# Self-attention with a group norm over found partners: five tiles of eight in high and low parts, and a later hand-over between engines

**Profile.** One profiled execution on the slowest core, in us unless ns is written; L12 is line 12 of the kernel. 1 busy time (PEld: TensorE's weight loads), 2 busy tenths in 40 slices (PEclk: granted clock), 3 DMA queues, 4 the chain that ended last, 5 costly groups with the idle time before them and its releaser, 6 DMA issues.

```text
span 211.8 us, 2308 instructions
## 1 busy us (share of the span) xinstructions
PE 187.0 (88%) x727; PEld 115.9 (55%) x727; DVE 174.3 (82%) x317; ACT 144.4 (68%) x256; POOL 34.4 (16%) x39
## 2 busy tenths in 40 slices
PE   7599979999999999999999999999999999983100
PEld 2454546465765676566756675667566756371000
DVE  6678989979898889989898989888988898766650
ACT  2548976799379955995599658985799378740320
POOL 0200210034003400160007000520034001001400
PEclk9969999999999999999999999999999999996555
DMA  5880000000000000000000000000000000000198
GB/s 209 315 330 0 0 3 0 3 0 0 0 3 0 0 0 0 0 3 2 0 0 2 0 0 3 0 0 0 0 3 2 0 0 0 0 3 2 57 400 335
DMA packets 2892, 8.87 MB, mean 42 GB/s; under 512 B 320, under 2 KB 448, under 8 KB 2880
## 3 DMA queue, kind: packets, MB, share of 16 engines
q1 hardware_dynamic: 2304, 7.34, 9.0%
q10 hardware_dynamic: 576, 1.38, 1.7%
HBM read 4.52 MB, written 4.19 MB: 41 GB/s over the span
## 4 chain that ended last, share of the span: by engine, by line
PE 73%; DVE 11%; ACT 6%; issue 5%; POOL 1%; DVEq 0%; ACTq 0%; POOLq 0%
PE o_ps L602 40%; PE s_ps L583 12%; PE w_ps L572 7%; PE w_ps L577 6%; PE w_ps L617 3%; PE w_ps L611 2%; DVE nmax L376 2%; ACT probs L292 2%; PE o_ps L569 2%; DVE y_all L562 1%; DVE probs_low L390 1%; DVE g_parts L399 1%; DVE y_all L414 1%; ACT probs_high L298 1%; ACT fg_neg L285 1%
## 5 line engine op out<-in xcount | busy, mean ns | idle before, releaser
L292 ACT ACTIVATE probs<-s_ps,nmax 128x1024 f32<-128x1024 f32 x64 | 71.0, 1109 | 40.4 <-DVE nmax L376 40.2
L602 PE MATMUL o_ps<-probs,vnorm 128*128 128x512 f32 x192 | 89.9, 592 | 0.5 <-DVE y_all L414 0.5
L376 DVE TENSOR_REDUCE nmax<-s_ps 128x1 f32<-128x1024 f32 x64 | 78.0, 1220 | 12.8 <-PE s_ps L583 12.3
L583 PE MATMUL s_ps<-g_parts,f_parts 128*128 128x512 f32 x128 | 52.0, 489 | 3.8 <-DVE g_parts L399 2.2
L602 PEld LDWEIGHTS o_ps<-probs,vnorm 128*128 128x128 f32 x192 | 35.7, 189 | 28.0 <-issue 22.8
L240 POOL TENSOR_TENSOR f_parts<-fg,fg_neg 64x512 fp32r<-64x512 f32 x14 | 24.0, 1715 | 122.2 <-ACT fg_neg L285 122.2
L583 PEld LDWEIGHTS s_ps<-g_parts,f_parts 128*128 128x128 f32 x128 | 21.4, 191 | 20.1 <-issue 15.1
L390 DVE TENSOR_TENSOR probs_low<-probs,probs_high 128x1024 fp32r<-128x1024 f32 x16 | 19.5, 1220 | 1.4 <-ACT probs_high L298 1.3
L309 ACT ACTIVATE vnorm<-values,rinv 128x128 f32<-128x128 f32 x48 | 18.8, 392 | 0.0
L577 PEld LDWEIGHTS w_ps<-wd,x_all 128*128 128x128 f32 x112 | 14.7, 192 | 6.7 <-issue 6.7
L399 DVE TENSOR_TENSOR g_parts<-fg,fg_neg 64x512 fp32r<-64x512 f32 x16 | 14.0, 872 | 4.9 <-ACT fg_neg L285 4.1
(11 more groups left out here) (90 smaller groups left out, 169.2 us busy)
## 6 DMA issues: line engine op xcount, KB each, us to landing
x_all<-x_dram SPq DMA_DIRECT2D x7, 512.0 KB, 6.1
out_dram<-y_all SPq DMA_DIRECT2D x5, 512.0 KB, 5.8
out_dram<-y_all ACTq DMA_DIRECT2D x2, 512.0 KB, 4.1
x_all<-x_dram SPq DMA_DIRECT2D x2, 256.0 KB, 3.7
out_dram<-y_all SPq DMA_DIRECT2D x2, 256.0 KB, 2.2
wd<-wide_dram ACTq DMA_DIRECT2D x1, 256.0 KB, 4.3
wd<-wide_dram ACTq DMA_DIRECT2D x1, 66.5 KB, 3.4
```

Of the source, the lines that this page charges most:

```text
L292: nc.scalar.activation(probs[t][:, :], s_ps[t % 2][:, :], ACT.Exp, bias=nmax[:, t:t + 1], accum_out=rsum[:, t:t + 1]).then_inc(exp_done, 1)
L376: nc.vector.reduce_max(nmax[:, t:t + 1], s_ps[t % 2][:, :], AX_X, negate=True).then_inc(max_ready, 1)
L583: last = nc.tensor.matmul(s_ps[t % 2][:, h], f_parts[par][:, t * P:(t + 1) * P], g_parts[par][:, h], start=True, stop=True)
L602: last = nc.tensor.matmul(o_ps[:, halves[h]], weights[:, :], rows[:, halves[h]], start=(t == 0 and n == 0), stop=(t == T - 1 and n == len( ...
```

**Timings so far.**

| | before |
|---|---|
| time, median of 3 (lowest, highest) | 213.56 us (213.44, 213.78) |
| profiled execution: its time, its span | 213.6 us, 211.8 us |
| TensorE matmul busy | 187.0 us (88%) |
| VectorE busy | 174.3 us (82%) |
| ScalarE busy | 144.4 us (68%) |
| GpSimd busy | 34.4 us (16%) |
| chain that ended last | PE 73%, DVE 11%, ACT 6%, issue 5%, POOL 1% |

**Reference program.**

```python
x_f = einsum('oc,bcn->bon', Wf, xf) + bf     # 16 x 1024 for each image
x_g = einsum('oc,bcn->bon', Wg, xf) + bg     # 16 x 1024
x_h = einsum('oc,bcn->bon', Wh, xf) + bh     # 128 x 1024, the values
s = einsum('bci,bcj->bij', x_f, x_g)         # 1024 x 1024
beta = softmax(s, axis=-1)
o = einsum('bci,bij->bcj', x_h, beta)
y = x + gamma * o
# second layer
nrm = norm(y, over positions); y_n = y / max(nrm, 1e-12)
cos = einsum('bcn,bdn->cd', y_n, y_n) / B
idx = top_k(-abs(cos).T, 4)                  # per channel: itself left in, three partners
mean, var: of the sums and squares over the channel and its partners, per image
out = gn_gamma * (y - mean) / sqrt(var + 1e-5) + gn_beta
```

**Patch.** Five tiles (1, 2, 4, 5, 7) of the images after the first are in parts, four (0, 2, 4, 7) in the last image, none in the first. The low parts of the probabilities and of the values move from VectorE to GpSimd, the scaling of the values from ScalarE to VectorE, with a sum that nothing reads, and the high values go to ScalarE. Scores run four tiles ahead; the exponential, the high part and the low part of a tile each come a slot after the work before them. The copy of f and g is gone: ScalarE negates from PSUM, one VectorE addition over 128 rows makes the parts of f and g, and a DMA moves those of g to the rows of f. The projection of f and g goes two images ahead. y is written over x. The gram of an image is made and added within the next image's stage.

The diff, cut to its core; most removed lines are left out, they stand in the kernel above.

```diff
 BANK = 512
-AHEAD = 3
-SCALED = 2
-SPLIT = (3, 7)
+AHEAD = 4
+PROBS = 6
+PARTS = 5
 PARTNERS = 3
...
+WHOLE_FIRST = (0, 1, 2, 3, 4, 5, 6, 7)
+WHOLE_LATER = (0, 3, 6)
+WHOLE_LAST = (1, 3, 5, 6)
+SCORED_FIRST = (3, 5, 6, 7, 9, 10, 11, 12)
 def build(nc, x, wide, out):
...
+    TH = T // H
+    L = B - 1
+    TILES = T * B
+    assert C == P and H == 2 and T == 8 and B >= 3
+    def is_split(n):
+        return n % T not in (WHOLE_FIRST if n < T else WHOLE_LATER if n < T * L else WHOLE_LAST)
+    SPLIT_TILES = [n for n in range(TILES) if is_split(n)]
+    split_at = {n: i for i, n in enumerate(SPLIT_TILES)}
+    def scored_by(n):
+        return SCORED_FIRST[max(n, 0)] if n < T else min(n + AHEAD + 1, TILES)
+    def handled(n, lag):
+        if n < T:
+            return range(scored_by(n - 1), scored_by(n))
+        return range(scored_by(max(n - 1 - lag, T - 1)), scored_by(max(n - lag, T - 1)))
+    def due(n, first, later):
+        def through(k):
+            return min(k + (first if k < T else later) + 1, TILES)
+        return range(through(n - 1), through(n))
...
+                for h in range(H):
+                    sp.wait_ge(parts_ready, H * b + h + 1)
+                    sp.dma_start(g_rows[b % 2][f_rows, halves[h]].bitcast(F32),
+                                 fg_parts[b % 2][g_part_rows, halves[h]].bitcast(F32)).then_inc(g_moved[h], 16)
             sp.wait_ge(v_out, 1)
...
+            sp.dma_start(out[0][:, halves[0]], xy[:, 0, halves[0]]).then_inc(stored, 16)
...
+            pool.wait_ge(zeros_set, 2)
+            def low_part(n):
+                i = split_at[n]
+                pool.wait_ge(high_ready, i + 1)
+                nc.gpsimd.tensor_tensor(probs_low[i % PARTS][:, :], probs[n % PROBS][:, :],
+                                        probs_high[i % PARTS][:, :].bitcast(F32),
+                                        ALU.subtract).then_inc(low_ready, 1)
...
+            def low_values(n):
+                t = n % T
+                pool.wait_ge(vn_ready, n + 1)
+                pool.wait_ge(vh_ready, split_at[n] + 1)
+                nc.gpsimd.tensor_tensor(v_low[t][:, :], vnorm[t][:, :], v_high[t][:, :].bitcast(F32),
+                                        ALU.subtract).then_inc(vl_ready, 1)
+            for b in range(B):
+                for t in range(T):
+                    slot = T * b + t
+                    for n in handled(slot, 3):
+                        if is_split(n):
+                            low_part(n)
+                    for n in due(slot, 2, 1):
+                        if is_split(n):
+                            low_values(n)
+                    if b > 0 and t == 3:
+                        invert_norm(b - 1)
...
+            def negate_high(b, h):
                 act.wait_ge(fg_proj, H * b + h + 1)
...
+                if b > 0:
+                    act.wait_ge(parts_ready, H * (b - 1) + h + 1)
+                nc.scalar.activation(fg_neg[:, halves[h]], w_ps[:, halves[h]], ACT.Identity,
+                                     bias=low_bias[:, 0:1], scale=wd[:, NMASK:NMASK + 1]).then_inc(neg_ready, 1)
+            def exp(n):
+                act.wait_ge(max_ready, n + 1)
+                if n >= PROBS:
+                    act.wait_ge(attended, n - PROBS + 1)
+                nc.scalar.activation(probs[n % PROBS][:, :], s_ps[n % 2][:, :], ACT.Exp,
+                                     bias=nmax[:, n % T:n % T + 1],
+                                     accum_out=rsum[:, n % T:n % T + 1]).then_inc(exp_done, 1)
+            def high_part(n):
+                i = split_at[n]
+                act.wait_ge(exp_done, n + 1)
+                if i >= PARTS:
+                    act.wait_ge(attended, SPLIT_TILES[i - PARTS] + 1)
+                nc.scalar.activation(probs_high[i % PARTS][:, :], probs[n % PROBS][:, :],
                                      ACT.Copy).then_inc(high_ready, 1)
...
+            def high_values(n):
+                b, t = divmod(n, T)
+                act.wait_ge(rinv_ready, n + 1)
+                act.wait_ge(v_ready, H * b + t // TH + 1)
+                if b > 0:
+                    act.wait_ge(attended, n - T + 1)
+                nc.scalar.activation(v_high[t][:, :], values[b % 2][:, t, :], ACT.Copy,
+                                     scale=rinv[:, t:t + 1]).then_inc(vh_ready, 1)
...
+            for h in range(H):
+                negate_high(0, h)
+            for n in range(SCORED_FIRST[0]):
+                exp(n)
+            for b in range(B):
                 for t in range(T):
...
+                        exp(n)
+                        if b == 0 and is_split(n):
+                            high_part(n)
+                    if b > 0:
+                        for n in handled(slot, 2):
+                            if is_split(n):
+                                high_part(n)
+                    for n in due(slot, 2, 2):
+                        if is_split(n):
+                            high_values(n)
+                    if b == 0 and t == 0:
+                        negate_high(1, 0)
+                    if b == 0 and t == 1:
+                        negate_high(1, 1)
+                    if t == 7 and b + 2 < B:
+                        negate_high(b + 2, 0)
+                    if t == 0 and 0 < b < L:
+                        negate_high(b + 1, 1)
+                    if t == 2 and b > 0:
                         act.wait_ge(y_ready, H * b)
...
+                        nc.scalar.activation(squares[:, :], xy[:, b - 1, :], ACT.Square,
                                              accum_out=stats[:, b - 1 + B:b + B]).then_inc(sq_ready, 1)
...
+            def row_max(n):
+                dve.wait_ge(scores, n + 1)
+                nc.vector.reduce_max(nmax[:, n % T:n % T + 1], s_ps[n % 2][:, :], AX_X,
+                                     negate=True).then_inc(max_ready, 1)
+            def invert_sum(n):
+                dve.wait_ge(exp_done, n + 1)
+                nc.vector.reciprocal(rinv[:, n % T:n % T + 1], rsum[:, n % T:n % T + 1]).then_inc(rinv_ready, 1)
+            def scale_values(n):
+                b, t = divmod(n, T)
+                dve.wait_ge(rinv_ready, n + 1)
+                dve.wait_ge(v_ready, H * b + t // TH + 1)
+                if b > 0:
+                    dve.wait_ge(attended, n - T + 1)
+                nc.vector.tensor_scalar(vnorm[t][:, :], values[b % 2][:, t, :], rinv[:, t:t + 1], 0.0,
+                                        ALU.mult, ALU.add, accum_out=v_sums[:, t:t + 1]).then_inc(vn_ready, 1)
+            def parts(to, rows, h, done):
+                nc.vector.scalar_tensor_tensor(to, w_ps[rows, halves[h]], wd[rows, BFG:BFG + 1],
+                                               fg_neg[rows, halves[h]].bitcast(F32), ALU.add,
+                                               ALU.add).then_inc(done, 1)
...
+            def make_parts(b, h):
+                dve.wait_ge(neg_ready, H * b + h + 1)
+                parts(fg_parts[b % 2][:, halves[h]], slice(0, P), h, parts_ready)
+            def add_value_bias(b, h, source):
...
+            def residual(b, h):
+                nc.vector.scalar_tensor_tensor(xy[:, b, halves[h]], o_ps[:, halves[h]], wd[:, GAMMA:GAMMA + 1],
+                                               xy[:, b, halves[h]], ALU.mult, ALU.add,
+                                               accum_out=sums[:, h, b:b + 1]).then_inc(y_ready, 1)
...
             nc.vector.memset(warm[:, :], 0.0).then_inc(warm_set, 1)
...
             nc.vector.memset(half_cos[:, :], 0.0).then_inc(gram_added, 1)
             dve.wait_ge(wfg_in, 16)
+            nc.vector.tensor_tensor(low_bias[:, :], wd[:, BFG:BFG + 1], wd[:, NMASK:NMASK + 1],
+                                    ALU.mult).then_inc(bias_ready, 1)
             for h in range(H):
                 dve.wait_ge(neg_ready, h + 1)
...
+                parts(g_rows[0][f_rows, halves[h]], g_part_rows, h, g_head)
                 if h == 0:
...
             dve.wait_ge(const_in, 16)
...
+            add_value_bias(0, 0, o_ps)
+            row_max(0)
+            add_value_bias(0, 1, o_ps)
+            row_max(1)
+            invert_sum(0)
...
+            for b in range(B):
+                for t in range(T):
+                    slot = T * b + t
+                    if t == 0 and b > 0:
+                        dve.wait_ge(attended, T * b)
+                        for h in range(H):
+                            residual(b - 1, h)
+                    if t == 1 and b < L:
+                        make_parts(b + 1, 0)
+                    if t == 2 and b == 0:
+                        make_parts(1, 1)
+                    if t in (2, 3) and 0 < b < L:
+                        add_value_bias(b + 1, t - 2, w_ps)
+                    if t in (3, 4) and b == 0:
+                        add_value_bias(1, t - 3, w_ps)
+                    if t == 5 and b > 0:
+                        dve.wait_ge(yT_high, b)
+                        for h in range(H):
```

(195 more changed lines are left out.)

189 lines of the change are left out of this document (31 added, 158 removed).

**Forecast.** TensorE's issue time was taken to bound the kernel from the second image on; 213.56 - 5.9 - 0.7 + 0.3 + 1.0 - 0.5 - 1.0 = 206.8 us, stated as 206.5, likely 203 to 210.5.

**After the run.** Change in run time: -2.5%.

The changed kernel took 208.18 us (median of 4, 208.05 to 208.72) against 213.61 us before, a ratio of 0.9751 (95% interval 0.9732 to 0.9769): faster by 5.4 us. The profiled execution took 208.72 us, with a span of 206.9 us; the other three had spans of 206.2 to 206.4 us, so the profile shown is the longest of the four.

A forecast was written before the change was run, and what follows sets the result against it.

The forecast's parts named there:

- The direction and the main cause: Middle images: three more tiles in parts each, 0.33 us saved per tile, 5.9 us in all; chance of faster 0.86.
- That the other engines would keep up: Stages of about 21.2 us: VectorE about 19 to 19.5, ScalarE about 18.7, GpSimd about 15.5 us, so all fit.
- The way to slower that was named: Each image's eight VectorE scalings wait some 0.9 us behind GpSimd low parts: VectorE 26 us, kernel about 238; slower overall 0.11.
- The first image and the chain ahead of it: Opening: +0.3 us in the sum for lost tiles in parts, -0.5 us for an addition straight from PSUM.
- the first image's two tiles in parts become whole: First image: losing its two tiles in parts costs nothing to +0.7 us, as TensorE did not bound it throughout.
- Small stalls: Ends of stages, where residual, projections and gram hand one PSUM tile round: 1 us added.
- two further tiles in parts: Last image: two more tiles in parts save 0.7 us.
- The tail: End of kernel: the gram of the last image but one leaves it, with its scaling on VectorE, saving about 1 us.

**Why the prediction was right, and where its terms were off.**

**The direction and the main cause.** The prediction was that TensorE's issue time sets every stage from the second image on, and that a tile taken as three products of float32r parts passes in 1.39 us where a whole float32 tile takes 1.72 us. That is what happened, and it is more than the whole gain: in the profiled executions images 2 to 7 gave 5.58 us, and all the rest together lost 0.68. A middle stage went from 22.20 to 21.20 us, three tiles at 0.33 us, with TensorE busy for all of it in both kernels. With the number of tiles in parts put back to two, and all the rest of the change kept, the stage went back to 22.20 us and the kernel took 215.09 us in place of 208.18, and was no faster than before the change (213.6 us). So the new order of work is not itself a gain in these stages.

**That the other engines would keep up.** VectorE, ScalarE and GpSimd were forecast at about 19 to 19.5, 18.7 and 15.5 us a stage; they measured 18.24, 18.66 and 14.7. The move of the low parts to GpSimd is what makes the room. A low part takes 2.39 us there against 1.22 on VectorE, but GpSimd had 18 us of a stage to spare and VectorE 2.6. With five tiles in parts in the kernel before, low parts on VectorE, VectorE was busy 26.03 us of a 26.30 us stage and the kernel took 246.1 us (one run). What the move is worth by itself, with the rest of the change in place, was not tried.

The Trainium skill, on its page "GPSIMD Engine Reference", section "3.1 Elementwise — side-by-side cycle accounting", gives 4,497 ns for an addition of 2,048 float32 columns on GpSimd, which makes an estimate of 2.25 us for 1,024; the trace has 2.39 us for a subtraction of that size, so it agrees within 6%.

**The way to slower that was named.** The fear was that the eight scalings of an image wait behind GpSimd's low parts, as an addition on VectorE had done in the first image before. It was judged unlikely because each scaling reads one SBUF tensor and also writes a running sum. Right, and it is this form, with its added zero and its sum, that does it: as a plain product single scalings took up to 2.25 us, ending with the low part they had met, VectorE was busy 23.13 us of a 23.30 us stage, and the kernel took 223.45 us. The price named for it, 238 us, was too high: eight scalings of an image were to wait 0.9 us each, 7 us; in a middle stage three of the eight waited, for about 1.9 us each, and the other five took 0.35 us or less.

The Trainium skill says this on its page "SBUF — State Buffer", section "Who interferes with whom": of VectorE's operations `tensor_scalar` can take the port pair that it shares with GpSimd, but not in the form that also writes out its accumulator, and whoever comes second waits for the whole instruction of the first. The trace agrees on both counts: 2.25 us without the sum, 0.33 us with it.

**The terms that were off.** The sum came to 206.8 us and the forecast to 206.5, the measurement to 208.2. Four terms, by the profiled executions (213.6 us before; 208.72 us after, the longest of its four):

- The first image and the chain ahead of it were counted at -0.2 us; they measured +1.63. This is the term that failed. The forecast had nothing for TensorE's clock in the opening. In the kernel before TensorE stood idle for 2.25 us up to 10.50 us, and then ran at half clock from about 11.3 to 14.8 us, mostly over the projection of the second image. In the changed kernel the scores start earlier, TensorE idles for 2.10 us while it waits for the first exponential, and the half clock lasts from about 11.8 to 18.5 us, with the first whole tile and two scores in it, which took 4.43 us to pass. With eight products of zeros laid into that idle time the clock did not fall, the same work took 2.73 us, the first image 28.33 us from its first score in place of 30.22, and the kernel 207.35 us, 0.8 us less. An estimate from these times: without the 1.9 us the first image would have measured about -0.3, near the forecast.
- That the first image's two tiles in parts become whole was counted as 0 to 0.7 us lost. Against the same kernel with two in parts there it is a gain: that took 209.97 us, 1.8 us more, and TensorE waited in it 1.45 us for an exponential and 1.28 us for low values, more than the 0.66 us that two tiles in parts save.
- Small stalls were counted at 1.0 us, spread over the stages. In the five stages with TensorE busy 21.20 of 21.20 us there were none. Some came in the last image, where two further tiles in parts gave 0.29 us and not the 0.7 forecast: at its start TensorE waits 0.56 us for the addition of o to x, a time that in earlier images a projection for a later image fills. What else holds it was not tried.
- The tail was counted at -1.0 us for the gram that leaves it and measured -0.66. The forecast left out where that work goes: the changed kernel makes a gram in its second image (54.44 to 55.38 us, 0.94 us on TensorE, which is busy there throughout), and the kernel before makes none until the end of its own (58.09 us). So image 2 gained 0.65 us, where each of the next four gained 1.00, though it also got rid of a wait of 0.48 us at its start.

That the sum came within 1.4 us of the measurement is in part luck: the 1.0 us put down for stalls, of which the middle stages show none, made up for about half of what the clock cost.

Why the same kernel's clock falls in one execution and not in another stays open. The changed kernel with two tiles in parts in its later images ran once at full clock from 11.5 to 19 us, over an idle gap of 2.09 us, in 213.34 us, and four times with a lower mean clock, in 214.39 to 215.30 us. With the eight products all five executions had a mean clock of 0.953 to 0.956, without them the four of the changed kernel 0.941 to 0.946. The mean clock alone is a weak sign, since it covers the tail too: in the nine executions of the kernel before that were taken with most of these runs it lay between 0.945 and 0.959, in no order with the times (213.35 to 214.13 us).

**What to carry to other kernels.**

Where one engine is busy for a whole stage, price the change by that engine's issue time, read from the start of one group to the start of the next, and then ask whether each other engine can take the work that makes it possible; an engine that needs twice the time for a piece can still be the right place for it. When work goes to GpSimd, look at every VectorE instruction that runs beside it, and put those that would wait for it into a form that does not. An opening in which TensorE starts, stops and starts again deserves its own window of the granted clock: here the clock fell within a gap of 2.1 us and stayed down for 6 us after it had closed.

**What the runs showed of the hardware that was not expected.**

- A VectorE product of 128 x 128 that also adds a zero and writes a sum took 0.33 us beside a GpSimd subtraction of 2.37 us; the plain product, 0.26 us alone, took 2.25 us there.
- TensorE's granted clock fell from 1.00 to 0.50 (2.4 to 1.2 GHz) at about 11.8 us, in a gap of 2.1 us without products that closed at 12.42, and stayed there to about 18.5 us, over some 6 us of nearly unbroken work; it stayed at 1.00 when eight products, 1.90 us together, lay in the gap. In one execution of a kernel with the same first image it stayed at 1.00 over a gap of 2.09 us with nothing in it.
